# Four background banks and three single score banks in a fused attention and feed-forward kernel

**Profiler page.** How to read it: one execution, slowest core, us unless ns; L and a number is a source line. 1 busy time by engine, 2 the same in 40 slices (tenths; PEclk the granted TensorE clock), 3 DMA queues, 4 the chain that set the end, 5 groups by cost and what they waited for, 6 DMA issues and landing times. The chain is left out here.

```text
span 2403.0 us, 30679 instructions
## 1 busy us (share of the span) xinstructions
PE 2249.6 (94%) x10080; PEld 1147.3 (48%) x10080; DVE 1312.2 (55%) x3555; ACT 869.7 (36%) x1266; POOL 1341.8 (56%) x1231
## 2 busy tenths in 40 slices
PE   5999999999999998999999999999999988899987
PEld 2344444444444444444444444444444444767764
DVE  4755555555555555464646463646464663365664
ACT  3244444433434335434343434343434343011111
POOL 2176767666767676676767575757575741111110
PEclk9699999999999999999999999999999999999998
DMA  4534444443535362535353535363635431521100
GB/s 115 131 95 125 113 125 113 116 121 104 134 103 134 99 173 72 139 94 139 91 147 87 148 86 149 79 158 79 156 78 157 107 94 54 188 88 62 62 18 18
DMA packets 206268, 261.30 MB, mean 109 GB/s; under 512 B 74720, under 2 KB 91296, under 8 KB 206112
## 3 DMA queue, kind: packets, MB, share of 16 engines
q1 hardware_dynamic: 206112, 259.35, 40.9%
HBM read 169.87 MB, written 88.87 MB: 108 GB/s over the span
## 5 line engine op out<-in xcount | busy, mean ns | idle before, releaser
L689 POOL TENSOR_TENSOR acc<-acc,probs 128x512 f32<-128x512 f32 (+1 forms) x900 | 970.8, 1115 | 387.7 <-ACT probs L1039 387.7
L1039 ACT ACTIVATE probs<-ps_s 128x1024 f32<-128x1024 f32 (+2 forms) x640 | 551.9, 899 | 414.6 <-PE ps_s L836 172.8
L1094 DVE TENSOR_REDUCE partial<-ps_bg 128x1 f32<-128x512 f32 x768 | 491.1, 685 | 232.7 <-PE ps_bg L778 230.6
L834 PE MATMUL ps_s<-qq,kk 128*128 128x512 f32 (+3 forms) x1280 | 574.5, 449 | 26.8 <-ACT probs L1039 26.8
L855 PE MATMUL ps_o<-probs,v 128*64 128x512 f32 (+3 forms) x2560 | 541.2, 544 | 5.2 <-DVE num L1118 5.1
L836 PE MATMUL ps_s<-qm,kl 128*128 128x512 f32 (+3 forms) x1280 | 469.0, 366 | 0.0
L726 PE MATMUL ps_bg<-home,w_in 128*128 128x512 f32 x768 | 366.5, 601 | 14.9 <-DVE split L1076 10.8
L834 PEld LDWEIGHTS ps_s<-qq,kk 128*128 128x128 f32 x1280 | 244.6, 191 | 213.8 <-issue 155.2
L778 PE MATMUL ps_bg<-k_bf,q_bf 64*128 64x512 bf16 (+3 forms) x1280 | 272.3, 365 | 44.1 <-DVE split L1076 21.1
L1091 DVE CUSTOM_DVE_ANT_0 junk<-ps_bg,mask_q 128x512 bf16<-128x512 f32 (+3 forms) x512 | 230.8, 485 | 103.6 <-issue 102.4
L855 PEld LDWEIGHTS ps_o<-probs,v 128*64 128x64 f32 x2560 | 155.9, 136 | 236.1 <-issue 209.4
(11 more groups left out here) (109 smaller groups left out, 1889.1 us busy)
## 6 DMA issues: line engine op xcount, KB each, us to landing
high_and_low<-split SPq DMA_DIRECT2D x128, 512.0 KB, 5.9
qq<-high_and_low SPq DMA_DIRECT2D x64, 512.0 KB, 4.3
kk<-high_and_low SPq DMA_DIRECT2D x128, 256.0 KB, 5.2
qm<-high_and_low SPq DMA_DIRECT2D x64, 256.0 KB, 5.9
kl<-high_and_low SPq DMA_DIRECT2D x64, 256.0 KB, 6.3
e<-masked_weights SPq DMA_DIRECT2D x128, 128.0 KB, 3.0
scale<-inverse_sums SPq DMA_DIRECT2D x128, 128.0 KB, 2.9
heads_turned<-num SPq DMA_DIRECT2D x64, 256.0 KB, 3.5
```

What stands on the lines that cost most here:

```text
L689: g.tensor_tensor(acc[h][:, group % 2, q0:q0 + w], acc[h][:, group % 2, q0:q0 + w], probs[h][:, probs_slot(i, t), at:at + w], ALU.add).the ...
L834: pe.matmul(out, kk[:, h, kb * P:(kb + 1) * P], qq[:, h, q], start=True, stop=False, skip_group_check=True)
L1039: nc.scalar.activation(probs[h][:, probs_slot(i, t), 0:width], ps_s[:, h, 0:width], ACT.Exp, scale=SCORE_SCALE).then_inc(p_ready, 1)
L1094: e.reduce_max(to, of, AX.X).then_inc(max_read, 1)
```

**Timings so far.**

| what | value |
| --- | --- |
| time, median of 3 runs | 2410.23 us (2406.73 to 2414.44) |
| the profiled execution: its time, its span | 2404.84 us, 2403.0 us |
| TensorE matmuls busy | 2249.6 us (94%) |
| VectorE busy | 1312.2 us (55%) |
| ScalarE busy | 869.7 us (36%) |
| GpSimd busy | 1341.8 us (56%) |
| first score matmul of the loop | at 98.2 us |
| last score matmul of the loop | at 2011.8 us (start of the last one made with `kk`) |

**Computes.**

```python
x = residual                                   # (2, 2048, 256)
h = layernorm(x)
keys, queries, values = (einsum('bse,neh->bsnh', h, W) + b for W, b in ...)
scores = einsum('bknh,bqnh->bnqk', keys, queries) / 8
scores = where(q_idx < k_idx, 1e-10, scores)
probs = softmax(scores)
x = x + einsum('bqnh,nhe->bqe', einsum('bnqk,bknh->bqnh', probs, values), W_output) + Bias_output
# feed-forward: per block two linears, w = (q / 7.5 - 1) * scale of its group of 16, plus LoRA of rank 32
y = linear(x, 2 * blk); y = gelu(layernorm(y) * gamma + beta); x = linear(y, 2 * blk + 1) + x
```

**Patch.** The background gets four banks instead of three, and the scores three single banks instead of two double ones; PSUM's eighth bank stays with the value products. A score bank holds one half of a tile of one head, an exponential covers one half, and TensorE waits for the exponential three halves back. ScalarE's exponentials and its background work now stand in the order of TensorE's slots instead of tile by tile. The head's maxima of pair 0 stand among its projections (`FIRST_ORDER`). Batch 1's LayerNorm goes by single rows of tiles in successive slots, VectorE reads the denominators one slot earlier, and the dequantisation of the feed-forward weights waits for tiles of the last pair.

```diff
-DEN_LAG = 1
+DEN_LAG = 0
-BANKS = 3
+BANKS = 4
+FIRST_ORDER = [("proj", 0), ("turn", 2), ("proj", 1), ("proj", 2), ("proj", 3), ("max", 0), ("max", 1), ("turn", 1),
+               ("proj", 4), ("max", 2), ("max", 3), ("proj", 5), ("proj", 6), ("max", 4), ("max", 5), ("turn", 0),
+               ("proj", 7), ("max", 6), ("max", 7), ("proj", 8), ("proj", 9), ("max", 8), ("max", 9),
+               ("proj", 10), ("max", 10), ("max", 11), ("proj", 11)] + [("max", n) for n in range(12, NMAX)]
+SCORE_BANKS = 3
+def halves_of(t):
+    tile = TILES[t][1]
+    return [[n for n in range(2) if tile[n][3] // CH == half] for half in range(2 if tile[1][3] >= CH else 1)]
...
-STATS_AT = {3: 52, 2: 58, 1: 70, 0: 82}
+STATS_AT = {3: 50, 2: 56, 1: 66, 0: 78}
-XN_AT = {3: 70, 2: 76, 1: 88, 0: 100}
-TURN_AT = {3: 80, 2: 90, 1: 102, 0: 112}
+XN_AT = {3: 67, 2: 73, 1: 85, 0: 97}
+TURN_AT = {3: 76, 2: 82, 1: 94, 0: 106}
+CODES_TILE = [3, 4, 5, 6, 9, 10]
...
-        ps_s = ctx.enter_context(nc.psum_tensor("ps_s", [P, 2, 2 * CH], F32))
+        ps_s = ctx.enter_context(nc.psum_tensor("ps_s", [P, SCORE_BANKS, CH], F32))
...
                 def dequantise(l):
+                    pool.wait_ge(added_last, START + pool_ops_before(CODES_TILE[l] + 1))
...
-                def scores(t, h, n):
+                def scores(i, t, h, n):
...
-                    out = ps_s[:, h, at:at + w]
+                    blocks = halves_of(t)[at // CH]
+                    k = half_index(i, t, h, at // CH)
+                    if n == blocks[0] and k >= SCORE_BANKS:
+                        pe.wait_ge(p_ready, START + k - SCORE_BANKS + 1)
+                    bank_s = ps_s[:, k % SCORE_BANKS]
+                    out = bank_s[:, at % CH:at % CH + w]
...
                         for h in range(2):
                             if ni < N:
                                 scores_wait(ni, nt, h)
-                                pe.wait_ge(p_ready, START + 2 * NT * i + 2 * t + h + 1)
...
+                def exponentials(i, t, h, n):
...
+                    half = tile[n][3] // CH
+                    if n != halves_of(t)[half][-1]:
+                        return
+                    k = half_index(i, t, h, half)
+                    end = tile[n][3] + tile[n][2]
+                    act.wait_ge(s_ready, START + k + 1)
+                    nc.scalar.activation(probs[h][:, probs_slot(i, t), CH * half:end],
+                                         ps_s[:, k % SCORE_BANKS, 0:end - CH * half], ACT.Exp,
+                                         scale=SCORE_SCALE).then_inc(p_ready, 1)
...
                 for i in range(N):
-                    for t in range(NT):
...
-                            nc.scalar.activation(probs[h][:, probs_slot(i, t), 0:width], ps_s[:, h, 0:width], ACT.Exp,
-                                                 scale=SCORE_SCALE).then_inc(p_ready, 1)
...
+                    for n in range(SLOTS):
+                        t = n // 6 + 1
+                        if n % 6 < 4 and t < NT:
+                            exponentials(i, t, n % 6 // 2, n % 2)
+                        elif n % 6 < 4 and i + 1 < N:
+                            exponentials(i + 1, 0, n % 6 // 2, n % 2)
+                        for u in range(NPROJ):
+                            if PROJ_SLOT[u] == n and i + 1 < N:
+                                high(i + 1, u)
```

More of the change, by code:

```diff
@@ L115, in pair_of, with half_index, tile_end @@
     return i if kind == "den" else values_pair(i, kind, c)
-BANKS = 3
-STATS_AT = {3: 52, 2: 58, 1: 70, 0: 82}
+BANKS = 4
[7 more added lines that the diff above has]
+    return [[n for n in range(2) if tile[n][3] // CH == half] for half in range(2 if tile[1][3] >= CH else 1)]
+HALVES_TO = [2 * sum(len(halves_of(k)) for k in range(t)) for t in range(NT + 1)]
+NHALF = HALVES_TO[NT]
+def half_index(i, t, h, half):
+    return NHALF * i + HALVES_TO[t] + len(halves_of(t)) * h + half
+def tile_end(i, t):
+    return NHALF * i + HALVES_TO[t + 1]
+STATS_AT = {3: 50, 2: 56, 1: 66, 0: 78}
 RSTD_TILE = {3: 10, 2: 11, 1: 13, 0: 15}
-XN_AT = {3: 70, 2: 76, 1: 88, 0: 100}
-TURN_AT = {3: 80, 2: 90, 1: 102, 0: 112}
+XN_AT = {3: 67, 2: 73, 1: 85, 0: 97}
+TURN_AT = {3: 76, 2: 82, 1: 94, 0: 106}
 N_LAYERS = 6
+CODES_TILE = [3, 4, 5, 6, 9, 10]
 def background(n_pairs_in_all, n_pairs):
-    order = [("proj", 0, u) for u in range(NPROJ)]
-    for n in range(NMAX):
-        order += [("max", 0, n)] + [(kind, 0, c) for (kind, c), at in zip(FIN_FIRST, FIRST_FIN_AT) if at == n]
+    order = []
+    for kind, n in FIRST_ORDER:
+        if kind != "turn":
+            order.append((kind, 0, n))
+        if kind == "max":
+            order += [(kind, 0, c) for (kind, c), at in zip(FIN_FIRST, FIRST_FIN_AT) if at == n]
     order += [(kind, 0, c) for (kind, c), at in zip(FIN_FIRST, FIRST_FIN_AT) if at == NMAX]
@@ L158 @@
 FIN_FIRST = [("vt", 3), ("vt", 2), ("vt", 1), ("mt", 3), ("mt", 2), ("mt", 1), ("mt", 0)]
-FIRST_FIN_AT = [5, 8, 11, LAST_MAX[3] + 3, LAST_MAX[2] + 3, LAST_MAX[1] + 3, NMAX]
+FIRST_FIN_AT = [8, 14, 16, LAST_MAX[3] + 3, LAST_MAX[2] + 3, LAST_MAX[1] + 3, NMAX]
 NFIRST = len(FIN_FIRST)
@@ L672, in _ @@
                                 invert_root(next_batch(i), c)
-                        pool.wait_ge(p_ready, START + 2 * NT * i + 2 * t + 2)
+                        pool.wait_ge(p_ready, START + tile_end(i, t))
                         if t == FIRST_TILE[group]:
@@ L697, in _ @@
                 normalise(N - 2, 0)
-                for l in range(n_layers):
+                for l in range(4):
                     dequantise(l)
                 masked_part(N - 1, 2)
+                for l in range(4, n_layers):
+                    dequantise(l)
                 normalise(N - 1, 3)
@@ L740, in turn_x @@
                                 pe.wait_ge(xs_ready, START + n - 2)
-                            to = ps_s[:, n % 2, s * CH:(s + 1) * CH]
+                            to = ps_s[:, s] if n % 2 else (ps_s[:, 2], ps_o)[s]
                         for t in range(4):
@@ L838, in scores @@
                     if diagonal:
-                        mm = pe.matmul(ps_s[:, h, at:at + P], ident_bf[:, :], never_above[:, :], start=False,
+                        mm = pe.matmul(bank_s[:, at % CH:at % CH + P], ident_bf[:, :], never_above[:, :], start=False,
                                        stop=True, skip_group_check=True)
-                    if n == 1:
+                    if n == blocks[-1]:
                         mm.then_inc(s_ready, 1)
@@ L847, in weighted @@
                     if n == 0:
-                        pe.wait_ge(p_ready, START + 2 * NT * i + 2 * t + 2)
+                        pe.wait_ge(p_ready, START + tile_end(i, t))
                         if t == FIRST_TILE[group]:
@@ L884, in _ @@
                 turn_x(0, 3)
[L885 to L896, removed]
+                for what, n in FIRST_ORDER:
+                    if what == "proj":
+                        project(0, n)
+                        continue
+                    if what == "turn":
+                        turn_x(0, n)
+                        continue
                     max_unit(0, n)
@@ L904, in _ @@
                             turn_values(0, c)
+                pe.wait_ge(consts, START + 1)
                 for h in range(2):
@@ L907, in _ @@
                     for n in range(2):
-                        scores(0, h, n)
+                        scores(0, 0, h, n)
                 turn_max(0, 0)
@@ L915, in _ @@
                                 scores_wait(ni, nt, h)
-                                pe.wait_ge(p_ready, START + 2 * NT * i + 2 * t + h + 1)
                             for n in range(2):
                                 if ni < N:
-                                    scores(nt, h, n)
+                                    scores(ni, nt, h, n)
                                 between(i, 6 * t + 2 * h + n)
@@ L971, in standardise, with standardise_tile @@
                 def standardise(batch, c):
+                    for t in range(4):
+                        standardise_tile(batch, c, t)
+                def standardise_tile(batch, c, t):
                     n = ln_count(batch, c)
                     b = n % 2
[L975 to L979, removed]
+                    if t == 0:
+                        act.wait_ge(shift_done, START + n)
+                    last = nc.scalar.activation(chunk_rows[c][:, t, :], chunk_rows[c][:, t, :], ACT.Identity,
+                                                bias=shift[:, b, t:t + 1], scale=rstd[:, b, t:t + 1])
+                    if t == 3:
+                        last.then_inc(xn_done, 1)
                 def take_x(batch, c):
@@ L984, in take_x @@
                     if batch == 0:
-                        nc.scalar.copy(xs[:, c].rearrange("p s t -> p (s t)"), ps_s[:, ln_count(0, c) % 2, :]
-                                       ).then_inc(xs_ready, 1)
+                        if ln_count(0, c) % 2:
```

(66 more changed lines are left out.)

**Outcome.** Faster: a run takes 2.6% less time than it did.

The changed kernel takes 2347.60 us (median of 4 runs, 2342.91 to 2351.76), against 2411.88 us for the kernel before over its 4 runs; the ratio is 0.9736, with a 95% interval of 0.9709 to 0.9762. The profiled execution took 2349.61 us, with a span of 2346.8 us.

The account below looks back on a forecast made before the run. TensorE was taken to bound the kernel, busy in nearly all of the loop over the 16 head pairs. Head, background banks, exponentials and the amount taken back summed to 2410 - 10 - 28 - 5 + 5 = 2372 us, range 2345 to 2404.

Parts of the forecast that it names:

- the fourth bank takes 28 us off the 40.5 us that TensorE is recorded to wait for background banks: Loop: a fourth background bank lets a unit be one bank later, removing 28 of 40.5 us of TensorE's waits.
- waits for exponentials, 26.8 us, give 5 us: Loop: half-width exponentials free banks sooner, but three single banks hold less than two double ones; 5 us gained of 26.8 us.
- maxima among the projections give about 10 us in the head: Head, before the first scores: pair 0's maxima among the projections fill VectorE's idle 14.6 us; about 10 us gained.
- take back 5 us for ScalarE and GpSimd: Loop: some 500 more ScalarE instructions set no bound; faster score tiles wait for GpSimd's additions to free weights; 5 us lost.
- The slower side: Loop: projection copies between half exponentials delay TensorE over 0.7 us in each of some 120 tiles; 2450 us; slower 0.10.

**Why the prediction was right in total, and where its steps missed.**

The forecast was 2372 us with a range of 2345 to 2404 us and faster at 0.80; the kernel took 2347.6 us, inside the range near its fast end. The likeliest value was 24 us too high. That it came so near is in part luck: two steps were off by 43 and 22 us, with opposite signs.

**Main cause.** The fourth background bank of PSUM made the kernel faster. With the old order in the head, the changed kernel takes 2329.1 us with four background banks and 2400.4 us with three: 71.3 us for one bank. The kernel before took 2411.9 us beside the changed one, and 2405.7 us beside these two. Taken as ratios to the kernel before that was measured beside each, everything else in the change gave 5 us, the bank 72 us, and the new order in the head took back 13 us, which makes the measured 64 us. About 30 us of the bank's worth is one chain in each pair. VectorE waits some 5 to 7 us at a reciprocal for the DMA of the denominators. The read that frees a projection's bank stands behind it, and TensorE waits for that bank in the pair's fourth tile (tile 3, counted from 0). Making the reciprocal five slots later took the three-bank kernel to 2364.3 us and the four-bank kernel to only 2322.8 us, so the bank's worth shrank to 41.5 us. The Trainium skill, "DVE: scalar operands, raw-bit mode, write accounting and state across instructions", section "Flops that outlive an instruction", says that VectorE's queue is one in-order queue; by that rule, the trace agrees, the read behind the reciprocal started 0.27 us after it (722.39 and 722.66 us in the three-bank kernel).

**The step "the fourth bank takes 28 us off the 40.5 us that TensorE is recorded to wait for background banks".** The mechanism was right, the size was not: 71.3 us, of which 3.1 us is in the head. Recorded idle time understates such a wait. Between three and four banks the loop differs by 66.3 us (1907.1 and 1840.8 us), of which TensorE's recorded idle time explains 37.8 us (63.2 and 25.4 us). For the other 28.5 us its matmuls are shown busy for longer: some 12 us of that, by an estimate, is the granted clock, which was at half speed (1.2 GHz) for 37 us of the loop with three banks and for 13 us with four, in five pairs right behind the wait in tile 3; the rest is spread over tiles that last a few tenths of a microsecond longer, and its cause inside them is not shown. The waits of one pass also replace each other, as the next point shows. And one term was mostly not the bank's: of the 8.6 us for the bank of the denominators, counted in the 40.5 us, 3.7 us are left with three banks too, before other units; VectorE's reading them one slot earlier is the likely cause, not tested alone.

**The step "waits for exponentials, 26.8 us, give 5 us".** All but 3.4 us of them went away, so 5 us was too low as a reading of the waits. Alone they are worth little, though: with tiles in halves, four score banks, ScalarE's old order and three background banks they were gone as well (2.4 us left), and a pair was only 1.1 us shorter (121.2 and 120.1 us), since TensorE waited longer for the background bank in tile 3 (1.6 us a pair where it was 0.7 us). That kernel took 2389.2 us, beside 2405.7 us for the kernel before, and this includes the spread LayerNorm. I had come to think afterwards that ScalarE's new order removed these waits; the same run showed that they go without it.

**The step "maxima among the projections give about 10 us in the head".** It had the wrong sign. The first scores came at 109.9 us instead of 98.2 us, and with the old order and all else changed at 94.5 us; the kernel then took 2329.1 us instead of 2347.6 us (13 us less by the same ratios). I had read VectorE's idle 14.6 us between 20 and 40 us as room to fill. It filled 2.2 us of it. In exchange most projections had to go round TensorE, ScalarE and VectorE and be followed by maxima in all four banks before the next one could have a bank, VectorE's busy time between 60 and 80 us fell from 18.3 to 13.9 us, and the last projections, on which all stores and loads of the first pair depend, came late. The row of maxima was issued to the DMA at 107.7 us instead of 90.9 us, and TensorE waited for it.

**The step "take back 5 us for ScalarE and GpSimd".** Nothing of it shows. ScalarE got 512 more instructions and 52 us more busy time and is still idle for 61% of the span; GpSimd's additions for full tiles waited less for exponentials than before (290 us against 388 us) and held nothing up that the waits show.

**The slower side.** The strongest case against was that projection copies standing between two half exponentials make TensorE wait for the third score bank, more than 0.7 us at each of some 120 tiles, for 2450 us (0.7 us at 120 tiles is 84 us, which on top of the 2372 us would be 2456 us). It did not happen: the changed kernel waits for exponentials once, 3.4 us, and three instead of four score banks, beside three in the background, cost 5 us in all, within the intervals (2400.4 and 2395.3 us).

The Trainium skill, "Perfetto Trace Analysis", section "Matmul Optimizations", advises to use all eight PSUM banks. The runs go further: two kernels that both use all eight, one for the value products and then four for scores and three for background, or three and four, took 2395.3 and 2329.1 us, so here it counted which ring got the bank.

**What to carry to other kernels.**

When several rings of buffers share one memory, ask which ring's wait ends last, and try one buffer more there and one less elsewhere: the same bank was worth 71 us in one ring and about 5 us in the other. Look also at what the engine that frees the buffer waits for just ahead of it, since moving the reciprocal, and with it that one DMA wait, behind the reads gave 36 us (45 us by the ratios to the kernel before) without any buffer. And don't fill an engine's idle stretch with work that holds the buffers the longest chain (here projection, store, load, first score) needs next.

**What the runs showed that I had not expected.**

Removing TensorE's waits for exponentials, 1.6 us in each pair, shortened a pair by only 1.1 us, as the wait before the projection in tile 3 grew by 0.9 us. A wait of 2 us could cost more than itself: in the three-bank kernel the granted clock was 0.50 from 1217 to 1220 us, just behind a wait of 1.96 us, and a group of score matmuls that takes 0.62 us at the full clock took 1.09 us there. TensorE's granted clock in the head went the other way than the time: between 60 and 80 us it was 0.80 of full speed in the changed kernel and 0.50 before, yet TensorE was busy for less of that stretch (14.61 against 18.06 us) and the head ended 11.7 us later, since VectorE and the DMA chain set its pace.
